# Expert rows in DRAM: two experts interleaved and loaded by one transfer

## The edit

A row has 584 floats (2336 B) instead of 577 (2308 B). The slots of experts 2k and 2k+1 alternate in DRAM, so that slot p of both makes 4672 contiguous bytes. One transfer loads the rows of both, one packet per partition; it is issued behind the weights of the even expert, once the four-earlier pair has been transposed and its weights and token numbers read. The fill of the slots uses the same pairs.

```diff
-ROW = D + E + 1
+ROW = 584
-                xe = sb(expert_rows, "xe", [P, SLOTS, ROW])
+                xe = sb(expert_rows, "xe", [P, SLOTS // 2, 2, ROW])
-            S_xe = [sem(f"rows_in{i}") for i in range(SLOTS)]
+            S_xe = [sem(f"rows_in{i}") for i in range(SLOTS // 2)]
                     def fill_slots(e, n):
-                        sp.dma_start(a["slots"][ds(e * P, n * P), :].rearrange("(e p) c -> p e c", p=P),
-                                     a["empty"].unsqueeze(1).to_broadcast([P, n, ROW])).then_inc(S_fill, 16)
+                        sp.dma_start(a["slots"][ds(e * P, n * P), :].rearrange("(e p two) c -> p e (two c)", p=P, two=2),
+                                     a["empty"].unsqueeze(1).to_broadcast([P, n // 2, 2 * ROW])).then_inc(S_fill, 16)
-                    def load_rows(e, i):
-                        sp.dma_start(xe[:, i, :], a["slots"][ds(e * P, P), :]).then_inc(S_xe[i], 16)
+                    def load_rows(e, pair):
+                        sp.dma_start(xe[:, pair, :, :], a["slots"][ds(e * P, 2 * P), :].rearrange("(p two) c -> p two c", two=2)).then_inc(S_xe[pair], 16)
...
-                    for i in range(SLOTS):
-                        load_rows(i, i)
+                    for pair in range(SLOTS // 2):
+                        load_rows(2 * pair, pair)
                     with sp.Fori(1, E // SLOTS) as q:
                         for i in range(SLOTS):
                             e = SLOTS * q + i
-                            sp.wait_ge(S_ws, e - SLOTS + 1)
                             sp.wait_ge(S_gm, e - SLOTS + 1)
-                            load_rows(e, i)
                             load_weights(e, i)
+                            if i % 2 == 0:
+                                sp.wait_ge(S_xt, e - SLOTS + 2)
+                                sp.wait_ge(S_ws, e - SLOTS + 2)
+                                load_rows(e, i // 2)
...
-                        pe.wait_ge(S_xe[i], 16 * (q + 1))
+                        pe.wait_ge(S_xe[i // 2], 16 * (q + 1))
...
-                            nc.vector.tensor_tensor(key, HB[3][:, 0:E], first_slot[:, :], ALU.add)
+                            nc.vector.scalar_tensor_tensor(out=key, in0=HB[3][:, 0:E], scalar=2.0, in1=first_slot[:, :],
+                                                           op0=ALU.mult, op1=ALU.add)
...
-    m["first_slot"] = np.broadcast_to((np.arange(E) * P + 1).astype(np.float32), (P, E))
+    m["first_slot"] = np.broadcast_to((np.arange(E) // 2 * 2 * P + np.arange(E) % 2 + 1).astype(np.float32), (P, E))
```

More of the change, by code:

```diff
@@ L792, in rows_T @@
                         e = SLOTS * q + i
-                        pe.wait_ge(S_xe[i], 16 * (q + 1))
+                        pe.wait_ge(S_xe[i // 2], 16 * (q + 1))
                         wait(pe, S_xc, e - 1)
                         for k in range(KT):
-                            last = nc.tensor.transpose(CX[i % 2][:, k * P:(k + 1) * P], xe[:, i, k * P:(k + 1) * P], ident[:, :])
+                            last = nc.tensor.transpose(CX[i % 2][:, k * P:(k + 1) * P], xe[:, i // 2, i % 2, k * P:(k + 1) * P], ident[:, :])
                         last.then_inc(S_xt, 1)
@@ L1295, in route @@
                         elif part == 1:
-                            nc.vector.tensor_copy(r[:, ROW - 1:ROW], number[:, :])
+                            nc.vector.tensor_copy(r[:, D + E:D + E + 1], number[:, :])
                             dve.wait_ge(S_lg, i + 1)
@@ L1364, in _ @@
                             dve.wait_ge(S_sm, 16 * 4)
+                            nc.vector.memset(row[:, :, D + E + 1:ROW], 0.0)
                             nc.vector.memset(ones[:, :], 1.0)
@@ L1397, in gated @@
                         e = SLOTS * q + i
-                        dve.wait_ge(S_xe[i], 16 * (q + 1))
+                        dve.wait_ge(S_xe[i // 2], 16 * (q + 1))
                         wait(dve, S_ys, e - SLOTS + 1)
@@ L1401, in gated @@
                             dve.wait_ge(S_add[i % 2], 16 * (2 * q + i // 2 - 1))
-                        nc.vector.tensor_scalar(wsc[:, i:i + 1], xe[:, i, ds(D + e, 1)], 0.5, None, ALU.mult)
-                        nc.vector.tensor_copy(tok[:, i:i + 1], xe[:, i, ROW - 1:ROW]).then_inc(S_ws, 1)
+                        nc.vector.tensor_scalar(wsc[:, i:i + 1], xe[:, i // 2, i % 2, ds(D + e, 1)], 0.5, None, ALU.mult)
+                        nc.vector.tensor_copy(tok[:, i:i + 1], xe[:, i // 2, i % 2, D + E:D + E + 1]).then_inc(S_ws, 1)
                         dve.wait_ge(S_et, e + 1)
@@ L1585, in arrange @@
     m["before"] = np.triu(np.ones((P, P), np.float32), 1)
-    m["first_slot"] = np.broadcast_to((np.arange(E) * P + 1).astype(np.float32), (P, E))
-    m["empty"] = np.concatenate([np.zeros((P, D + E), np.float32), (T + np.arange(P, dtype=np.float32)).reshape(P, 1)], 1)
+    m["first_slot"] = np.broadcast_to((np.arange(E) // 2 * 2 * P + np.arange(E) % 2 + 1).astype(np.float32), (P, E))
+    m["empty"] = np.zeros((P, 2, ROW), np.float32)
+    m["empty"][:, :, D + E] = T + np.arange(P)[:, None]
+    m["empty"] = m["empty"].reshape(P, 2 * ROW)
     m["number"] = np.arange(P, dtype=np.float32).reshape(P, 1)
```

## The program it belongs to

```
probs = softmax(x @ gate_w.T); w, sel = top_k(probs, 8); w /= sum(w)
pos = how many earlier (token, choice) pairs chose the same expert   # in order of token
valid = pos < 128
xin[e, pos] = x[token]                     # 64 experts, 128 slots each
h = silu(xin @ wg[e]) * (xin @ wu[e])      # 512 -> 192
out[e] = h @ wd[e]                         # 192 -> 512
y[token] += out[e, pos] * w * valid
```

## Where the time went without the edit

| What | us |
|---|---|
| median of 3 runs | 1752.13 (1738.34 to 1754.48) |
| profiled execution | 1757.35 |
| its span in the trace | 1755.2 |
| TensorE busy | 1511.9 |
| chain of waits, DMA of rows (`xe<-slots`) | 12% of the span |

### Its profile

How to read it: one execution, slowest core, us unless ns; L and a number is a source line. 1 busy time by engine, 2 the same in 40 slices (tenths; PEclk the granted TensorE clock), 3 DMA queues, 4 the chain that set the end, 5 groups by cost and what they waited for, 6 DMA issues and landing times. The chain is left out here.

```text
span 1755.2 us, 19390 instructions
## 1 busy us (share of the span) xinstructions
PE 1511.9 (86%) x5792; PEld 1033.5 (59%) x5792; DVE 1063.4 (61%) x1591; ACT 589.7 (34%) x1034; POOL 794.3 (45%) x491
## 2 busy tenths in 40 slices
PE   6999966899958899988999899999981998889992
PEld 3444423577636777766887787778771554444451
DVE  4887678887798887889988845543552222222220
ACT  4444632344534435343433322122210222222220
POOL 3467853354734446534644416671466222222222
PEclk9999987999969999999999999999995999999996
DMA  6999673356644677656665469996630899999997
GB/s 203 255 279 279 189 244 100 104 157 200 193 136 154 191 218 218 210 183 226 189 184 176 146 198 326 352 329 198 202 105 15 244 314 302 294 298 307 311 310 129
DMA packets 193536, 380.35 MB, mean 217 GB/s; under 512 B 20994, under 2 KB 95106, under 8 KB 192944
## 3 DMA queue, kind: packets, MB, share of 16 engines
q1 hardware_dynamic: 173424, 339.44, 62.3%
q0 software_dynamic: 20032, 39.92, 9.5%
HBM read 301.65 MB, written 124.35 MB: 243 GB/s over the span
## 5 line engine op out<-in xcount | busy, mean ns | idle before, releaser
L1434 POOL TENSOR_TENSOR y<-y,hc 128x2048 f32<-128x2048 f32 x64 | 293.0, 4578 | 252.9 <-DVE hc L1275 252.9
L576 PE MATMUL bank<-tokT,ring 128*128 128x512 f32 x768 | 308.5, 402 | 13.7 <-DVE xall L1130 7.2
L1257 DVE TENSOR_TENSOR_SCAN bx<-bank,state,bx 128x512 f32<-128x512 f32 x256 | 312.7, 1268 | 0.8
L578 PE MATMUL bank<-tokT,ring 128*128 128x512 f32 x768 | 303.3, 395 | 0.0
L577 PE MATMUL bank<-tokT,ring 128*128 128x512 f32 x768 | 303.0, 394 | 0.0
L927 ACT ACTIVATE bank<-dl,an 128x512 f32<-128x512 f32 x256 | 171.0, 684 | 329.0 <-DVE bx L1257 328.9
L1440 POOL TENSOR_TENSOR act<-th,act 128x512 fp32r<-128x512 f32 x96 | 126.2, 1315 | 269.6 <-ACT act L851 269.3
L805 PE MATMUL bank<-wgu,xeT 128*128 128x384 f32 x512 | 177.7, 490 | 0.0
L576 PEld LDWEIGHTS bank<-tokT,ring 128*128 128x128 f32 x768 | 146.4, 191 | 50.3 <-issue 17.6
L588 PE MATMUL bank<-ring,act 128*128 128x512 f32 x360 | 147.3, 409 | 24.7 <-DVE th L1119 19.4
L578 PEld LDWEIGHTS bank<-tokT,ring 128*128 128x128 f32 x768 | 146.4, 191 | 32.4
(11 more groups left out here) (147 smaller groups left out, 2033.2 us busy)
## 6 DMA issues: line engine op xcount, KB each, us to landing
ring<-w_all SPq DMA_DIRECT2D x288, 512.0 KB, 3.7
wgu<-wgu_in SPq DMA_DIRECT2D x64, 768.0 KB, 12.8
wde<-wd_in SPq DMA_DIRECT2D x64, 384.0 KB, 10.4
slots<-empty_in SPq DMA_DIRECT2D x16, 1154.0 KB, 8.5
xe<-slots SPq DMA_DIRECT2D x64, 288.5 KB, 10.8
w_all<-staged_u SPq DMA_DIRECT2D x64, 256.0 KB, 3.4
w_all<-fst SPq DMA_DIRECT2D x48, 256.0 KB, 3.9
w_all<-staged_d SPq DMA_DIRECT2D x32, 256.0 KB, 3.7
```

The source lines that it names most:

```text
L576: nc.tensor.matmul(b[:, :], w[:, k, 0, :], x[:, 0, k, :], start=(k == 0), stop=False)
L578: last = nc.tensor.matmul(b[:, :], w[:, k, 1, :], x[:, 0, k, :], start=False, stop=(k == KT - 1))
L1257: nc.vector.tensor_tensor_scan(bx[:, k, :], dA[k % 2][:, :], bx[:, k, :], state[:, k, n:n + 1], ALU.mult, ALU.add).then_inc(S_sc, 1)
L1434: nc.gpsimd.tensor_tensor(y[c % 2][:, :, :], y[c % 2][:, :, :], hc[:, :, :], ALU.add).then_inc(S_ya, 1)
```

## Measured

Change in run time: +0.61%.

The kernel after the change takes 1762.52 us (median of 20 runs, 1751.55 to 1770.03) against 1751.32 us (20 runs, 1736.86 to 1765.87): a ratio of 1.0061, 95% interval 1.0039 to 1.0083, so 11 us slower. The profiled execution took 1765.07 us, its span is 1762.8 us, 7.6 us more than the 1755.2 us of the one before.

What follows compares the result with a forecast made beforehand. The prediction took transfers to bound the expert stage, with TensorE waiting for rows. From 1752.1 us it took 2 for packets, added 0.6 for padding, 5.4 for an empty queue and 1 for the first pair: 1757 us, range 1732 to 1785.

Steps and rivals of the forecast that it cites:

- The lead shrinks to one step and the queue's reserve to almost nothing.: Expert stage: rows issued one step ahead instead of two; a pair needs at least 11.1 us against 11.5 us of transfers.
- 0.1 us per expert for moments without work in the queue, 5.4 us.: Expert stage: allowance for times when the shrunken queue runs empty, 0.1 us per expert, adding 5.4 us.
- Transfers bound the stage at 5.77 us per expert, before and after.: Expert stage: row loads take 5.77 us per expert against TensorE's 4.96 us step, so transfers remain the bound.
- Wider packets save 2 us.: Expert stage: 72 fewer packets per expert at 8 ns over 16 engines, 0.04 us each, some 2 us for 54 experts.
- The fill of the slots costs nothing; the first pair lands 1 us later.: Slot fill: wider rows are free as DMA is spare there; expert stage: first pair lands later than one expert's rows, 1 us.
- The way to the other side, 1735 us.: Expert stage: if 2308 B rows cost 40 ns more each, an expert gains 0.32 us; faster by over 1% had chance 0.17.
- the late issue's own terms of the sum: Expert stage: costs added for issuing the pair late, 5.4 us for moments without queued work and 1 us for the first pair.

## Review

### Why the prediction came out near, and where its steps missed

The forecast was 1757 us, slightly slower within 1%; measured was 1762.5 us, a ratio of 1.0061.

The main cause, shown by runs: the change issues one transfer for two experts late, behind the even expert's down weights, so that its landing lies on TensorE's path in every pair. With the pair issued earlier and nothing else changed the kernel took 1731.5 us (0.9872 of before); with the pair still late but loaded by two transfers, 1739.8 us (0.9966). Lateness alone is not enough: with the old rows, two transfers and the late order it took 1742.6 us (0.9945). One transfer has one completion, so the first expert waits for the rows of the second. The Trainium skill, page "DMA: Bandwidth & Descriptors", section "Why a DMA increments its semaphore by 16 and not by 1", says that only the full count means that all data landed. The traces agree: issued at the same place in the order, a transfer of both experts landed in 5.1 us, transfers of one expert in 4.7 us (medians), and two pairs without a step of TensorE at its lower clock (a slow step, below) took 22.2 to 22.9 us with one transfer, about 21.1 us with two. The packets of the one transfer are also twice as wide (4672 B); that this costs nothing when late is argued from the earlier issue, where the same packets came out faster, and was not tried by itself.

- *The lead shrinks to one step and the queue's reserve to almost nothing.* Right. Landing fell from 10.8 to 5.1 us, where the terms of the sum (1.5 us for the weights ahead, 2.3 for the pair, 1.7 fixed) made 5.5; a pair, from its issue over landing and one step of TensorE to the next issue, was forecast at 11.1 us at least, and pairs neither with a slow step nor right behind one took 10.6 to 11.9.
- *0.1 us per expert for moments without work in the queue, 5.4 us.* Mis-sized, and for want of a mechanism. The stage, from the first to the last of the 64 accumulating transfers, grew by 9.6 us, 0.15 us per expert. TensorE waited for rows as long as before (28.8 against 28.9 us in 300 us), but in 23 waits of up to 2.5 us instead of 50 of up to 1.1. Seven gate-and-up products, each behind a wait of 1.97 to 2.50 us, ran in part at 1.2 GHz (mean granted clock 0.62 to 0.78) and took 3.5 to 4.4 us instead of 2.75; two pairs with one such step took 23.8 to 25.0 us, two without 22.2 to 22.9. Seven times the 1.9 us between their means is about 13 us (an estimate), more than the whole loss; part of it is the longer landing in front of such a step (about 6 us). The Trainium skill, page "TensorE: Matmul & The Clock Gate", section "HAM oscillation — how this bites in real kernels", describes TensorE falling back to the low clock when it waits for DMA between tiles, and starting the next tile cold; the trace agrees in kind in these seven steps, but the waits of the page's kernel are about 3 to 5 us, and here they were shorter. No run held the clock fixed, so its share is read from the traces, not isolated.
- *Transfers bound the stage at 5.77 us per expert, before and after.* Wrong. That was what the kernel before reached, not a limit: with the same packets in the late order a pair took 10.56 us, 5.28 us per expert, and with the pair in one transfer issued earlier two pairs took 21.04 us, 5.26 us per expert, with the engines as busy (share 1.05). The same queue's packets took less engine time per MB (share x us x 16 engines / MB): 0.804 x 300 x 16 / 77.81 = 49.6 us before, 0.772 x 290 x 16 / 79.86 = 44.9 us with the pair issued earlier.
- *Wider packets save 2 us.* Wrong in total, though hidden here by the late issue: with both issued early, pairs in one transfer took 0.9872 of the kernel before and single rows 1.0001, 15 us apart by their medians, 12 us in the stage. The rows' own packets gave about what was forecast: in the packet records of 1400 to 1690 us one of 4672 B took 189 ns on average, two of 2308 B 2 x 99 ns, or 64 x 9 / 16 = 36 ns per expert. Most of the difference is in the weights' packets, which the prediction left as they were: 192 against 220 ns for the down weights' (96 of 4096 B), 275 against 284 ns for the others (128 of 6144 B), together 0.24 us per expert. Why these became faster was not taken apart; the two runs differ in padding, interleaving and number of transfers too.
- *The fill of the slots costs nothing; the first pair lands 1 us later.* The first landing took 3.33 us against 2.83, half of that; the fill shows no cost.
- *The way to the other side, 1735 us.* Its gain of 17 us was taken from the time before, without the late issue's own terms of the sum; taken from the forecast of 1757 us it gives 1740 us.

That the forecast was near is in part luck: the sum had neither the wait for the second expert's rows nor the low clock, and nothing for the weights' packets, and these pull to opposite sides.

### What to carry to other kernels

When transfers are merged, look at when the first consumer needs its part and how long the whole takes to land from the new place of issue: here the kernel with the merged transfer took 0.987 of before with its landing covered, and 1.006 with the transfer issued some 4 us later. A busy DMA share of 1.05 does not prove that a rate is the limit: order of issue alone changed what the engines moved. Equal sums of waiting are not equal costs on TensorE: here fewer and longer waits stood before every step at its lower clock.

### What the runs showed that was not expected

The order of issue alone, with the same packets, changed the rate of the loads: q1, the queue of the loads, used 49.6 us of engine time per MB before the change, 0.783 x 290 x 16 / 80.18 = 45.3 us with the late order alone, and in a second run of the kernel before 0.802 x 290 x 16 / 74.44 = 50.0 us. From 1500 to 1600 us the engines were as busy and moved less; before, then with the late order alone (stretch, its length, busy us of PE, PEld, DVE, ACT and POOL with instructions in brackets, granted TensorE clock, DMA share, GB/s):

```profile
1500.00:1600.00 100.00, 88.01 (x307) 47.80 (x307) 21.62 (x85) 27.29 (x52) 26.18 (x17) 1.00 1.05 298
```

```profile
1500.00:1600.00 100.00, 95.59 (x342) 54.00 (x341) 23.93 (x95) 29.28 (x57) 29.24 (x19) 1.00 1.06 326
```

Both traces of the kernel before are of executions above its median (1757.35 against 1751.32 us, 1760.18 against 1745.78 us), and that of the late order is of one below its median (1737.66 against 1742.6 us). So the usual difference is smaller than these traces show: by the times it is 0.55% of the kernel. The accumulating transfers share the engines with these loads; whether they meet them less often in the other order was not tried, and the cause stays open.

With the late order one kernel can run in two ways: with the pair's layout and two transfers, pairs of pairs took 23.8 us while slow steps recurred and 21.1 us from about 1500 us on, in the same execution.
